# Edge lists made between the steps of the projection, and one-hots of the second edge phase on ScalarE

## The diff under test

`prepare_edges` and `node_tables` are replaced by one phase, `prepare_and_project`. It has the same 16 batches and the projection in 49 steps. On every engine a function `lists(n)` stands in step `n` and does the piece of list work that belongs there: the batches in steps 12 to 27 on VectorE, 13 to 28 on TensorE and ScalarE, 14 to 29 on the queue of transfers. The slots are computed by comparisons on VectorE instead of 32 matmuls. The rows have four buffers and are normalized two steps ahead. The input is read directly, without a copy of it. In the edge phase with `gat` the one-hots come from ScalarE as in the first. In the last experts' phase the loads of weights are issued before those of rows.

```diff
-def prepare_edges(nc, c, x, src, dst, dist, dr):
+def prepare_and_project(nc, c, x, src, dst, dist, weights, dr, q):
+    NC, RW, NST, R2, XR, PB = 3 * D, D + 264, NBLK // 2, 2 * P, 4, 8
+    AT_LAST, AT_LASTF, AT_WIDE, AT_LESS, AT_EDGE, AT_SPREAD, AT_SLOTS = 1, 4, 5, 6, 7, 8, 9
+    AT_ROWS, AT_BATCH, AT_TURN, AT_STORE = 11, 12, 13, 14
+    AT_ENDS, AT_NEXT, AT_FLAG, AT_FSTORE = 31, 33, 36, 38
...
+            def _(sp):
+                for c0, ap in weights:
+                    sp.dma_start(w[:, :, c0:c0 + D], ap.rearrange("(c p) n -> p c n", p=P)).then_inc(s_w, 16)
+                for n in range(XR):
+                    load(n)
                 sp.dma_start(dr["dst"][0:1, 0:E], dst.rearrange("(a e) -> a e", a=1)).then_inc(s_pad, 16)
...
-                sp.dma_start(dr["x"][0:N, :], x).then_inc(s_copy, 16)
...
+                for n in range(NST):
+                    s = n % 2
+                    sp.wait_ge(s_ln, n + 1)
+                    sp.dma_start(two(dr["ln"], n), xln[:, n % XR, :, :]).then_inc(s_sl[n % XR], 16)
+                    if n + XR < NST:
+                        load(n + XR)
+                    sp.wait_ge(s_evd, 2 * n + 2)
+                    sp.wait_ge(s_eva, 2 * n + 2)
+                    sp.dma_start(two(dr["kv"], n), row[:, s, :, :]).then_inc(s_st[s], 16)
+                    lists(n)
...
             def _(pe):
+                def lists(n):
+                    b = n - AT_TURN
...
+                    elif 0 <= b < NIT:
+                        s = b % 2
+                        pe.wait_ge(s_rel, b + 1)
+                        if b >= 2:
+                            pe.wait_ge(s_out, b - 1)
+                        pe.transpose(pt[s][:, 0:TBS], f[0:TBS, s, 0, :], c.ident[0:TBS, 0:TBS])
+                        pe.transpose(pt[s][:, P:P + TBS], rel[0:TBS, s, :], c.ident[0:TBS, 0:TBS])
+                        pe.transpose(pt[s][:, 2 * P:2 * P + TBS], natd[0:TBS, s, :],
+                                     c.ident[0:TBS, 0:TBS]).then_inc(s_turn, 1)
+
+                turn(0)
+                for n in range(NST):
+                    product(n, 0)
+                    if n + 1 < NST:
+                        turn(n + 1)
+                    lists(n)
+                    product(n, 1)
...
             def _(v):
+                for n in range(2):
+                    stats(n)
+                    norm(n)
+                v.memset(q[:, 0:1, :], 0.0)
+                v.memset(q[:, 1:, D:], 0.0)
+                v.memset(row[:, :, :, :], 1.0).then_inc(s_c, 1)
...
+                for n in range(NST):
+                    if n + 2 < NST:
+                        stats(n + 2)
+                    if n:
+                        copy(n - 1, 1)
+                    if n + 2 < NST:
+                        norm(n + 2)
+                    copy(n, 0)
+                    lists(n)
+                copy(NST - 1, 1)
```

The pool engine's part is as before: it gathers batch `b` once batch `b - 2` has been converted and turned. In the edge phase, ScalarE and VectorE:

```diff
-                if not gat:
-                    for p in range(3):
-                        onehot(0, 0, p)
+                for p in range(3):
+                    onehot(0, 0, p)
...
-                        if ahead and not gat:
+                        if ahead:
                             onehot(og, os_, op)
...
-                def onehot(g, gs, p):
...
-                        t = v.tensor_scalar(S[:, k, 2 * p + i, :], c.iota[:, :], rel[:, k, 2 * p + i:2 * p + i + 1], None,
-                                            ALU.is_equal)
...
-                        if gat and ahead:
-                            onehot(og, os_, op)
```

In the last experts' phase and in the calls:

```diff
+                    if i + WR < TILES:
+                        weights(i + WR)
                     if i + R < TILES:
                         rows(i + R)
-                    if i + WR < TILES:
-                        weights(i + WR)
...
-        phase(prepare_edges, c, a["x"], a["src"], a["dst"], a["edge_attr3_1x1"], dr)
...
-            phase(node_tables, c.ident, "qkv", dr["x"],
...
+            phase(prepare_and_project, c, a["x"], a["src"], a["dst"], a["edge_attr3_1x1"],
```

More of the change, by code:

```diff
@@ L74, in sems @@
     return [nc.alloc_semaphore(name=f"{tag}_{n}") for n in names]
-def prepare_edges(nc, c, x, src, dst, dist, dr):
[L81 to L91, removed]
+def prepare_and_project(nc, c, x, src, dst, dist, weights, dr, q):
+    NPAD, HALF_T, PR = NE - E, NT // 4, 20
+    PC = NPAD // PR
+    NC, RW, NST, R2, XR, PB = 3 * D, D + 264, NBLK // 2, 2 * P, 4, 8
+    REST = N - (NBLK - 1) * P
+    AT_LAST, AT_LASTF, AT_WIDE, AT_LESS, AT_EDGE, AT_SPREAD, AT_SLOTS = 1, 4, 5, 6, 7, 8, 9
+    AT_ROWS, AT_BATCH, AT_TURN, AT_STORE = 11, 12, 13, 14
+    AT_ENDS, AT_NEXT, AT_FLAG, AT_FSTORE = 31, 33, 36, 38
+    assert PR * PC == NPAD and AT_FSTORE + 4 < NST - XR and NST % XR == 1
+    (s_w, s_c, s_own, s_bn, s_sd, s_ln, s_tp, s_xt, s_mm, s_evd, s_eva, s_go, s_zero) = sems(
+        nc, "front", "weights", "consts", "dve", "stats", "std", "normed", "turned", "xT", "product", "copied_dve",
+        "copied_act", "go", "cleared")
+    s_x = sems(nc, "front", *[f"rows{r}" for r in range(XR)])
+    s_st = sems(nc, "front", "stored0", "stored1")
+    s_sl = sems(nc, "front", *[f"ln_stored{r}" for r in range(XR)])
+    (s_fill, s_side, s_pad, s_last, s_pown, s_lastf, s_wide, s_less, s_edge, s_spread, s_t, s_rows, s_f, s_rel, s_mask,
+     s_turn, s_out, s_ends, s_endw, s_fin, s_fl, s_flw, s_list) = sems(
+        nc, "prep", "filled", "side", "padded", "last_loaded", "dve", "last_float", "last_wide", "compared", "edges",
+        "edges_wide", "tiles", "rows", "floats", "rel", "masks", "turned", "copied", "ends", "ends_written",
+        "ends_loaded", "flags", "flags_written", "lists_written")
+    s_n = sems(nc, "prep", "gathered0", "gathered1")
+    s_b = sems(nc, "prep", *[f"batch_stored{r}" for r in range(PB)])
+    with Scope(nc, "front") as m:
+        w = m.sb("w", [P, 2, NC])
+        xin = m.sb("xin", [P, XR, 2, D])
+        st = m.sb("st", [P, 2, 6])
+        mv = m.sb("mv", [P, 2, 2, 2])
+        sd = m.sb("sd", [P, 2, 2, 2])
+        eps = m.sb("eps", [P, 1])
+        xln = m.sb("xln", [P, XR, 2, D])
+        xT = m.sb("xT", [P, 2, 2, R2])
+        row = m.sb("row", [P, 2, 2, RW])
+        tail = m.sb("tail", [PR, 2, PC], I32)
+        ftail = m.sb("ftail", [PR, PC])
+        first = m.sb("first", [1, 1], I32)
@@ L114, in prepare_edges, with landed @@
         ne = m.sb("ne", [P, 2, P])
[L115 to L125, removed]
+        mask = m.sb("mask", [P, PB, MW])
+        tsrc = m.sb("tsrc", [P, PB, P], I32)
+        trel = m.sb("trel", [P, PB, P])
+        tdist = m.sb("tdist", [P, PB, P])
+        pT = [m.ps(f"pT{i}", [P, 512]) for i in range(2)]
+        pq = [m.ps(f"pq{i}", [P, 1024]) for i in range(2)]
+        pt = [m.ps(f"pt{i}", [P, 512]) for i in range(2)]
+        two = lambda ap, n: ap[n * R2:n * R2 + R2, :].rearrange("(k p) d -> p k d", p=P)
+        by_slot = lambda a: a.rearrange("a (i p) -> (a p) i", p=TBS)
+        cols = slice(0, TBS)
+        FILLS = 9
+        def landed(n):
+            return (n // XR + 1) * 16 + (16 if n == NST - 1 else 0)
         with nc.Block() as block:
@@ L147, in _ @@
[L147 to L159, removed]
@@ L173, in _ @@
+                for s in range(2):
+                    sp.wait_ge(s_st[s], len(range(s, NST, 2)) * 16)
+                for r in range(XR):
+                    sp.wait_ge(s_sl[r], len(range(r, NST, XR)) * 16)
+                for s in range(PB):
+                    sp.wait_ge(s_b[s], NIT // PB * 64)
+                sp.wait_ge(s_side, 4 * 16)
+                sp.wait_ge(s_list, 2 * 16)
+                sp.wait_ge(s_flw, 4 * 16)
             @block.gpsimd
             def _(pool):
-                pool.iota(islot[:, :], [[1, NS]], base=0, channel_multiplier=0).then_inc(s_fill, 1)
@@ L193, in _ @@
             def _(pe):
[L194 to L215, removed]
+                def turn(n):
+                    pe.wait_ge(s_ln, n + 1)
+                    for k in range(2):
+                        for h in range(2):
+                            t = pe.transpose(pT[n % 2][:, (2 * k + h) * P:(2 * k + h) * P + P],
+                                             xln[:, n % XR, k, h * P:h * P + P], c.ident[:, :])
+                    t.then_inc(s_tp, 1)
@@ new lines, in product @@
+                def product(n, k):
+                    if k == 0:
+                        pe.wait_ge(s_xt, n + 1)
+                    if n:
+                        pe.wait_ge(s_evd, 2 * n + k - 1)
+                        pe.wait_ge(s_eva, 2 * n + k - 1)
+                    for lo, hi in ((0, 512), (512, NC)):
+                        for h in range(2):
+                            t = pe.matmul(pq[k][:, lo:hi], xT[:, n % 2, h, k * P:k * P + P], w[:, h, lo:hi],
+                                          start=(h == 0), stop=(h == 1))
+                    t.then_inc(s_mm, 1)
@@ new lines, in lists @@
+                def lists(n):
+                    b = n - AT_TURN
+                    if n == AT_WIDE:
```

(136 more changed lines are left out.)

421 lines of the change are left out of this document (102 added, 319 removed).

## The computation

```python
def _L0_gnn_ref(x, WQ, WK, WV, ...):          # on _layernorm(x)
    q = (x @ WQ).reshape(n, 8, 32); k = ...; v = ...
    score = einsum('ehd,ehd->eh', q[dst], k[src]) / sqrt(32)
    m = segment_max(score, dst); ex = exp(score - m[dst]); denom = segment_sum(ex, dst)
    out = segment_sum((ex / denom[dst])[..., None] * v[src], dst)
    ...                                        # times W_out, graph norm, gelu
def _L1_gnn_ref(feat, dist, W, w_att_src, w_att_dst, src, dst):   # on _layernorm(x)
    ft = (feat @ W).reshape(n, 4, 64)
    e = leaky(e_src[src] + e_dst[dst])         # the scores, one for each of 4 heads
    a = exp(e - segment_max(e, dst)[dst]) / denom[dst] * dist
    return segment_sum(ft[src] * a, dst)
```

## Baseline

| what | us |
|---|---|
| time, median of 3 | 8434.56 |
| time of the profiled execution | 8438.47 |
| its span | 8436.8 |
| TensorE busy | 6685.7 (79%) |
| VectorE busy | 5777.8 (68%) |
| GpSimd busy | 4503.2 (53%) |
| ScalarE busy | 3431.0 (41%) |

### One profiled run, no edit

How to read it: one execution, slowest core, us unless ns; L and a number is a source line. 1 busy time by engine, 2 the same in 40 slices (tenths; PEclk the granted TensorE clock), 3 DMA queues, 4 the chain that set the end, 5 groups by cost and what they waited for, 6 DMA issues and landing times. The chain is left out here.

```text
span 8436.8 us, 128144 instructions
## 1 busy us (share of the span) xinstructions
PE 6685.7 (79%) x33600; PEld 4998.7 (59%) x33600; DVE 5777.8 (68%) x16050; ACT 3431.0 (41%) x10075; POOL 4503.2 (53%) x4446
## 2 busy tenths in 40 slices
PE   2889999999999998247965888888888887599992
PEld 1556666666666666246754555555555555477772
DVE  3469999999999997761136777777777777623322
ACT  0247777777777773223422222222222222222220
POOL 3036777777777770270046777777777774500004
PEclk6999999999999999558987778888887786599996
DMA  5456777777777773554356344444444444355554
GB/s 147 157 174 186 192 192 191 192 191 190 192 191 193 192 188 91 184 172 129 119 178 201 105 105 106 105 105 105 105 105 105 105 106 97 116 165 167 175 168 153
DMA packets 813876, 1274.13 MB, mean 151 GB/s; under 512 B 274566, under 2 KB 585110, under 8 KB 812734
## 3 DMA queue, kind: packets, MB, share of 16 engines
q0 software_dynamic: 272448, 833.22, 36.0%
q1 hardware_dynamic: 540755, 432.95, 17.2%
HBM read 1070.02 MB, written 211.92 MB: 152 GB/s over the span
## 5 line engine op out<-in xcount | busy, mean ns | idle before, releaser
L687 POOL DMA_INDIRECT att_kv<-kv,att_idx x1872 | 1895.5, 1013 | 1141.0 <-issue 681.1
L687 POOL DMA_INDIRECT gat_att_vst<-ft,gat_att_idx x1872 | 1888.6, 1009 | 607.1 <-issue 545.7
L765 PE MATMUL gat_att_pag<-gat_att_msg,gat_att_S 128*128 128x260 f32 x3744 | 1339.9, 492 | 260.7 <-DVE gat_att_msg L971 247.5
L765 PE MATMUL att_pag<-att_msg,att_S 128*128 128x264 f32 x3744 | 1088.9, 414 | 71.1 <-DVE att_msg L971 53.2
L765 PEld LDWEIGHTS gat_att_pag<-gat_att_msg,gat_att_S 128*128 128x128 f32 x3744 | 806.0, 239 | 560.7 <-DVE gat_att_msg L971 402.0
L723 PE MATMUL att_pqd<-sum_acc,att_ST 128*128 x3744 | 988.3, 387 | 17.3 <-DVE att_prod L955 4.4
L809 ACT CAST gat_att_ST<-gat_att_pST 128x256 bf16<-128x256 f32 x936 | 347.7, 371 | 1453.2 <-PE gat_att_pST L700 1396.5
L765 PEld LDWEIGHTS att_pag<-att_msg,att_S 128*128 128x128 f32 x3744 | 640.2, 190 | 363.3 <-DVE att_msg L971 296.0
L723 PEld LDWEIGHTS att_pqd<-sum_acc,att_ST 128*128 128x128 f32 x3744 | 709.0, 192 | 134.6 <-issue 30.4
L955 DVE TENSOR_TENSOR att_prod<-att_kv,att_pqd 128x512 f32<-128x512 f32 x936 | 633.9, 677 | 70.7 <-DMA att_kv<-kv,att_idx 57.4
L971 DVE TENSOR_TENSOR att_msg<-att_vst,att_alpha 128x528 f32<-128x528 f32 x936 | 658.2, 703 | 17.3 <-DVE att_fl L896 0.7
(11 more groups left out here) (474 smaller groups left out, 11623.8 us busy)
## 6 DMA issues: line engine op xcount, KB each, us to landing
sexp_w<-in_L_ffn_w_dram SPq DMA_DIRECT2D x112, 1024.0 KB
att_kv<-kv,att_idx POOLq DMA_INDIRECT x1872
gat_att_vst<-ft,gat_att_idx POOLq DMA_INDIRECT x1872
top_row<-tok SPq DMA_DIRECT2D x106, 256.0 KB, 2.8
ytok<-top_y SPq DMA_DIRECT2D x106, 256.0 KB
kv<-qkv_row SPq DMA_DIRECT2D x50, 520.0 KB
sexp_row<-stok SPq DMA_DIRECT2D x56, 260.0 KB, 2.7
sy<-sexp_y SPq DMA_DIRECT2D x56, 256.0 KB
```

What stands on the lines that cost most here:

```text
L687: pool.indirect_dma_start(row, None, rows_t, IndirectOffsetOnAxis(ap=idx[:, k, 2 * p + i:2 * p + i + 1], axis=0)).then_inc(s_g[p % R], 16)
L765: t = pe.matmul(pag[p % 2][:, 0:AW], S[:, gs % RG, 2 * p + i, :], msg[:, p % 2, i, :], start=(i == 0), stop=(i == 1))
```

## Measured

Change in run time: -3.6%.

The kernel after takes 8136.64 us (median of 8 runs, 8125.22 to 8148.45). The kernel before, run on the same chip, takes 8439.18 us (8 runs). The ratio is 0.9642, with a 95% interval of 0.9631 to 0.9652: about 302 us less. The prediction was 8250 us, with a range of 8200 to 8305, so the saving was under-predicted by a good third.

What follows compares the result with a forecast made beforehand. The prediction took TensorE to set the pace in the projection and GpSimd's gathers in the second edge phase. From 8435 us it took 174 and 10 us, giving about 8250 us, range 8200 to 8305.

Steps and rivals of the forecast that it cites:

- the second edge phase: Second edge phase: GpSimd's gathers set the pace, VectorE's 508 us of one-hots mostly off the path; 10 us less.
- the order of loads for the last experts: Last experts' phase: reordering the loads of expert weights gives nothing.
- The front phase: Ahead of the first edge phase: lists placed in the projection's steps; first edge phase begins near 350 instead of 524 us.
- A step: Projection: without the 0.9 us wait for normalized rows, about 5.9 to 6.0 us instead of 6.6; 49 take about 293 us.
- transposes, late gathers and slot arithmetic: List work in the projection: about 10 us, 16 us, and 15 us including early padding waits, cold clock and end.
- The step that failed: Second edge phase: gathers 1889 us busy, 546 us of issue time between them, only 61 us of other waits.
- The second step that failed: Last experts' phase: reordering the expert weights was put at nothing.
- The strongest rival: Second edge phase: ScalarE-TensorE loop at 2.85 us a pair instead of 2.6, 230 us more, 8480 us; chance of slower 0.03.
- ScalarE's other work in the phase: Second edge phase: about 0.75 us a pair beside 1300 ns of one-hots, within the 2.6 us a pair.

## Looking back

### Why the prediction was right and wrong

The main cause of the measured 302 us is the merged front phase. With it alone (one-hots and load order as before) the kernel took 8232.29 us, 0.976 of the kernel before: 202 us of the 302. In the two profiles the first edge phase starts at 341.4 us instead of 524.0. The measured 8136.64 us lie below the range of 8200 to 8305 us for two other reasons: the second edge phase, forecast 10 us shorter, became 71.7 us shorter, and the order of loads for the last experts, taken as nothing, gave 36 to 50 us.

**The front phase: right, and a little too small.** The prediction was 174 us less, the profiles show 182.7. It rested on two things: the time in which the lists are made alone disappears, and TensorE no longer waits for normalized rows. Both happened. The merged phase takes 341 us including all the list work, less than the projection alone took before (524.0 less 174.2 us, where its first load was issued: 350 us). A step was put at 5.9 to 6.0 us and, without list work, is 5.60 us; the numbers at hand, 6.6 less 0.9, already gave 5.7. 49 steps at 5.60 us are 274 us, 19 less than was forecast, and the first product starts at 15.4 us, so 52 us are left for everything else, against the 41 us that were estimated for transposes, late gathers and slot arithmetic. Some 26 of these 52 us are waits of TensorE for VectorE's copies of the products, which the estimate did not name. The errors partly cancelled, and that the sum came so close is in part luck. With rows normalized only one step ahead and two buffers the front phase took 446.8 us, so the deeper lead is worth 105 us there, and merging without it gives about 77 us.

**The second edge phase: the mechanism was right, the conclusion from it wrong.** The prediction said that GpSimd's gathers set the pace and that VectorE's one-hots were mostly off the path, and counted 10 us less, out of 61 us of other waits around the gathers. The phase became 71.7 us shorter. The step that failed is that the gathers' own duration, 1889 us, was taken as fixed. It fell to 1818 us, and the idle time around the gathers did not move (607 us in both). In each pair VectorE computes the score of the rows that have just landed, and the message, a multiplication of gathered rows by their weights (128x512, both inputs in SBUF, 0.68 us). A gather that starts while VectorE runs the message takes as much longer as the message has left to run, less 0.10 to 0.16 us: 0.95 us without one, 1.37 us when 0.5 us are left. Before, 40% of the gathers fell on such a start, after 12%.

Three runs show that it is the place of VectorE's work. With the one-hots back on VectorE between score and message the phase took 2503.1 us and the gathers 1012 ns in the mean; with the one-hots made on ScalarE and once more on VectorE at that place, for nothing, 2492.2 us and 1007 ns; with them on VectorE but at the end of the pair, 2454.7 us and 985 ns. The timelines show why the place matters. Where VectorE's score waited for a landing, it started 0.3 us after the start of a gather in the median, before and after alike, and the next gather starts 1.25 us after that one. The message starts 0.47 us behind the score with the one-hots between them, so it runs from about 0.8 to 1.45 us and covers that start; without them it starts 0.08 us behind the score and is over at about 1.06 us. In such pairs the next gather started inside the message in 79% of the cases before and in 14% after.

With the one-hots at the end of the pair some 27 us of the 76 us remain. Part of it is the share of gathers that start inside a message, 0.18 over the whole phase against 0.12; the other part is that gathers outside one take 0.960 against 0.952 us. What causes the latter was not taken apart.

The Trainium skill, page "SBUF — State Buffer", section "Who interferes with whom", says that a VectorE instruction with two SBUF inputs contends with GpSimd instructions that read SBUF. By that rule, the lengthened gathers fit: the message has two SBUF inputs and a gather has its indices in SBUF. The trace agrees in a control too: in the kernel after, the 449 gathers that started inside VectorE's addition into the block sums, which has one input in PSUM, took 0.946 us in the mean and none over 1.0, and 76 of the 91 that started inside the scaling of the same sums, with both inputs in SBUF, took over 1.0 us.

**The last experts: taken as nothing, worth 36 to 50 us.** The second step that failed: the prediction put the order of the two loads at nothing, without a reason, and did not look at the waits of that phase. There TensorE waited 65.7 us before the hidden product (the experts' first matrix product), after the start of the phase; the profile calls it "issue", and what the program waits for at that place are the weights. With only the old order put back the kernel took 8186.43 us, 44 us more, and the phase 948.6 instead of 898.6 us. The idle time moved from the hidden product to the transposes and became less, and the same matmuls ran at a mean granted clock of 0.98 instead of 0.95, which is between the two levels of 1.2 and 2.4 GHz: busy 817 instead of 842 us. In the trace the clock fell to 1.2 GHz in 20 stretches with the old order put back and in 4 in the kernel after, each time within 1.4 us of the end of a wait of TensorE of 2.0 us or more.

**The first edge phase: 14 us that nobody forecast and that I cannot put down to the change.** Its instructions are the same. It took 2689 us before and 2675 after, but in the six other kernels that were run, where it is also the same, it took 2667.7 to 2692.5 us. What moves it stays open.

**The strongest rival, a loop of one-hot, transpose and copy through ScalarE and TensorE at 2.85 us a pair that would end at 8480 us, did not come about.** The prediction put ScalarE's other work in the phase at about 0.75 us a pair; in the trace of before it is 606.8 us, 0.65 us a pair. TensorE does now wait for the one-hots, 137 us in 936 pairs or 0.15 us a pair, but the pair takes 2427.3 / 936 = 2.59 us, less than the 2.67 us of before. In the first edge phase, where the same loop also carries the copy of the values, the timeline of before shows it turning in 2.21 us (starts of ScalarE's copy of the transposed one-hots at 2001.91 and 2004.12 us), as in more than a third of its turns; that row was there and would have allowed a smaller chance for it.

### What to carry to other kernels

When the profile says that one engine sets the pace, ask what its instructions' durations consist of before taking them as fixed: compare the mean with the shortest (1009 and 942 ns here), and look at what the other engines run while the long ones start. A phase that is bound elsewhere can swallow a preparation phase whole, but only if its own inputs are fetched far enough ahead; the lead was worth more than half of this merge. The order in which one queue issues two loads is part of the schedule: read the waits behind it before calling it neutral.

### What the runs showed of the hardware

A GpSimd gather of the second edge phase (issue of an indirect transfer of 128 rows) has a floor of 0.94 to 0.95 us, and at least 0.30 us lie between two of them, in every kernel run here. Its excess depends on which VectorE instruction runs at its start: in the kernels before and after and three of those run later, gathers that start 0.4 us before the end of the message take 1.22 to 1.23 us, and those that start 0.5 us before it 1.29 to 1.39 us. A message that begins after the gather's start does not lengthen it: 0.948 us in the mean of 797 such gathers in the kernel after. VectorE's one-hot comparisons (one SBUF tile of 128x128 and a column as inputs) do not lengthen the gathers in this way: before, the 55 gathers that started inside one with 0.2 us or more left took 0.949 us in the mean, and 3 of them over 1.0. Of the 25 that started in its last 0.1 us, where the message has often begun, 21 did.

The same section of the Trainium skill, "Who interferes with whom" on the page "SBUF — State Buffer", also reports that a `tensor_tensor` was not seen to stall transfers, and infers that it takes only the read side of the shared ports while writing descriptors needs the other. Here the measurement goes the other way for the transfers that GpSimd issues as gathers, as the rule of that section on two SBUF inputs would have it: the message is a `tensor_tensor`, and gathers that start under it wait for its end, 1.40 us instead of 0.95 for one that started 0.58 us before the message's end in the kernel after.
